# Two transformer layers with experts on eight cores: gates applied to token-major products, rotations moved, more blocks in fp16 parts, new order

**Trace summary.** The page is one execution under the profiler, slowest core; times in us unless marked ns, Lnnn a source line. Parts: engine busy times, 40 slices in busy tenths (PEclk is TensorE's granted clock), DMA queues, the critical chain, the costliest instruction groups (busy, mean ns, idle before and its releaser), DMA issues.

```text
span 180.4 us, 5097 instructions; the slowest of 8 cores (175.6 to 180.4 us)
## 1 busy us (share of the span) xinstructions
PE 165.7 (92%) x2073; PEld 110.4 (61%) x2073; DVE 144.4 (80%) x307; ACT 112.3 (62%) x178; POOL 94.8 (53%) x136
## 2 busy tenths in 40 slices
PE   8969789789889999799999999999999999999980
PEld 5746433343433655354645755567898899889980
DVE  7889999997999999769986998598739549593264
ACT  3221175656778767637989987999873755746400
POOL 6257908046050070502887689885547882765511
PEclk9978978996999999969999999999999999999998
DMA  5734221322601032002032000000000000001002
GB/s 148 176 99 98 74 47 35 116 60 89 117 5 62 28 64 75 18 0 88 3 65 93 2 0 5 5 0 4 0 4 0 5 0 5 0 29 33 0 0 58
DMA packets 12081, 7.70 MB, mean 43 GB/s; under 512 B 1929, under 2 KB 11914, under 8 KB 12058
## 3 DMA queue, kind: packets, MB, share of 16 engines
q1 hardware_dynamic: 11770, 7.06, 15.1%
q10 hardware_dynamic: 288, 0.33, 0.7%
HBM read 3.65 MB, written 0.52 MB: 23 GB/s over the span
## 4 chain that ended last, share of the span: by engine, by line
PE 65%; DVE 19%; ACT 5%; issue 5%; DMA 2%; POOL 2%; POOLq 0%; SPq 0%; DVEq 0%
PE psum L600 24%; PE psum L734 13%; DVE mx L914 10%; PE psum L689 5%; PE psum L674 4%; PE psum L717 4%; ACT pt L563 3%; PE psum L813 3%; PE psum L605 3%; DMA qk<-qs 2%; PE psum L789 2%; PE psum L756 2%; DVE qk L858 2%; DVE rot L897 2%; PE psum L633 1%
## 5 line engine op out<-in xcount | busy, mean ns | idle before, releaser
L563 ACT ACTIVATE pt<-psum 128x1024 f32<-128x1024 f32 (+1 forms) x64 | 56.6, 917 | 12.0 <-PE psum L717 11.3
L914 DVE TENSOR_REDUCE mx<-psum 128x4 bf16<-128x1024 f32 x32 | 37.4, 1219 | 1.9 <-PE psum L689 1.9
L917 DVE TENSOR_REDUCE mx<-psum 128x6 bf16<-128x768 f32 x32 | 29.6, 951 | 4.6 <-PE psum L689 4.6
L734 PE MATMUL psum<-pt,v 128*32 128x256 f32 (+1 forms) x512 | 32.2, 376 | 0.4 <-ACT pt L563 0.2
L504 POOL TENSOR_TENSOR cuts<-hid,cuts 128x512 f16<-128x512 f32 x22 | 24.9, 1161 | 14.2 <-ACT cuts L588 14.2
L979 DVE TENSOR_TENSOR hid<-hid,psum 128x1024 f32<-128x1024 f32 x16 | 19.2, 1218 | 14.0 <-ACT hid L579 11.5
L481 POOL TENSOR_TENSOR rstd<-ve,halfc 128x2 f32<-128x2 f32 (+1 forms) x12 | 9.8, 818 | 33.0 <-DVE ve L941 22.8
L475 POOL TENSOR_SCALAR_AFFINE_SELECT pt<-pt 128x512 f32<-128x512 f32 x32 | 20.1, 639 | 12.9 <-ACT pt L563 12.3
L689 PE MATMUL psum<-qk 31*128 31x128 f16 (+1 forms) x320 | 22.5, 249 | 2.5 <-DMA qk<-qs 1.1
L579 ACT ACTIVATE hid<-psum 128x1024 f32<-128x1024 f32 x16 | 16.4, 1022 | 12.7 <-POOL cuts L504 7.7
L600 PE MATMUL psum<-xs,w1s 128*128 128x256 f16 x192 | 23.0, 273 | 0.0
(11 more groups left out here) (114 smaller groups left out, 247.2 us busy)
## 6 DMA issues: line engine op xcount, KB each, us to landing
qk<-qs SPq DMA_DIRECT2D x24, 128.0 KB, 2.2
hid<-in_w SPq DMA_DIRECT2D x8, 128.0 KB, 2.7
w2s<-in_w SPq DMA_DIRECT2D x8, 128.0 KB, 3.4
xin<-in_x SPq DMA_DIRECT2D x4, 128.0 KB, 4.2
out<-z SPq DMA_DIRECT2D x4, 128.0 KB, 1.8
ropes<-in_rope SPq DMA_DIRECT2D x1, 256.0 KB, 4.0
pt<-in_w_a ACTq DMA_DIRECT2D x1, 192.0 KB, 4.2
pt<-in_w_b SPq DMA_DIRECT2D x1, 192.0 KB, 3.7
```

The source lines that it names most:

```text
L563: act.activation(pt[pt_at[at] % PT_SLOTS][:, :, 0:n], src, ACT.Exp, scale=SCALE).then_inc(a_free, 1)
L734: last = pe.matmul(ps[32 * j:32 * j + 32, start:T], v[u][:, kt, 2 * (J * (q // 2) + j) + q % 2, :], probs, start=kt == 0 and q % 2 == 0, s ...
L914: dve.tensor_reduce(mx[u][:, 1:3, heads], ps[:, :].rearrange("p (h t n) -> p t h n", t=TILES, h=2), AX.X, ALU.max).then_inc(d_free, 1)
L917: dve.tensor_reduce(mx[u][:, :, heads], blocks, AX.X, ALU.max).then_inc(d_free, 1)
```

**Timings so far.**

| | us |
|---|---|
| median of 3 runs | 180.9 (180.37 to 181.96) |
| profiled execution, slowest core | 182.08 |
| its span (core 2, first to last instruction) | 180.4 |
| spans of the eight cores | 175.6 to 180.4 |
| TensorE busy in the span | 165.7 (92%) |
| VectorE busy | 144.4 (80%) |
| ScalarE busy | 112.3 (62%) |
| GpSimd busy | 94.8 (53%) |

**Reference program.**

```python
# x: (32, 256, 128); 16 heads of 8; 8 experts of 256, two chosen per token
x = layernorm(x + attnA(x))          # stage A: qkv with bias, q and k rotated (rope), softmax over all keys, projection
h = x + attnB(norm(x) * ln1_w)       # stage B: causal attention, no rotation
n = norm(h) * ln2_w                  # stage M
probs = softmax(n @ router_w); rw, sel = top_k(probs, 2); rw = rw / rw.sum(-1)
y_all[e] = gelu(n @ w1[:, e]) @ w2[e]              # for each expert e
h = h + sum over the two chosen e of rw[e] * y_all[e]
out = layernorm(x + h)
```

**Change tried.**

- **Gates.** The steps `turn` and `gate` are gone, with the gates' fp16 parts, their transposed copy, the constant `picks` and its load, and the fp16 identity. `cut` and `down` wait for the gelu alone. Each `down` block is now a step with a bank of its own: the two experts' products for the two token tiles lie in four regions of 128 columns. VectorE reads each region and adds it, times the gate of its token and expert (a scalar of each partition), to `acc`: four instructions per block, 64 in all. The first adds to `x12`. The scale 1/64 of w2 is folded into the gates.
- **Parts.** `CUTS` holds fourteen of the sixteen blocks; only the last two of the last sequence stay in fp32.
- **Rotations.** For sequences 2 and 3, ScalarE reads `qk` from PSUM and adds the bias (four instructions of 256 columns per sequence), and GpSimd multiplies by `ropes` (two instructions of 512 columns per sequence). The constants of these two sequences' `qk` tiles are filled by GpSimd.
- **Order.** All steps stand in a new order, with eleven `W busy` for ten. Before, seven of them stand in stage A and three late in stage B; after, ten and one.

```diff
-CUTS = [(u, c) for u in range(UNITS) for c in range(UPS) if c < UPS - 1 - (u == UNITS - 1)]
+CUTS = [(u, c) for u in range(UNITS) for c in range(UPS) if u < UNITS - 1 or c < UPS - 2]
...
 ORDER = """
-W busy 0 | W load 0 | W split 0 | A pack 0 | W vals 0 | A in 0 | W busy 1 | W wide 0 | W split 1 | A qk 0 0 | A qk 0 1
...
+W vals 0 | A pack 0 | W split 0 | A in 0 | W split 1 | A qk 0 0 | A qk 0 1 | A in 1 | A pack 1 | W vals 1 | W busy 0
+W busy 1 | W bias 0 | W wide 0 | A in 2 | A in 3 | W busy 2 | A qk 1 0 | A qk 1 1 | W split 2 | W load 0 | A v 0
+W busy 3 | A max 0 0 | A max 0 1 | A v 1 | A v 2 | A qk 2 0 | A max 0 2 | W busy 4 | A max 0 3 | W busy 5 | A max 0 4
+A split 0 | W vals 2 | A qk 2 1 | A max 0 5 | A mt 0 0 | W busy 6 | A max 0 6 | W busy 7 | W load 1 | A split 1
+A max 0 7 | A xpb 0 | A exp 0 0 | A max 1 0 | W busy 8 | A mt 0 1 | A exp 0 1 | A max 1 1 | W load 2 | A exp 0 2
+A max 1 2 | A exp 0 3 | A max 1 3 | A qk 3 0 | A max 1 4 | A exp 0 4 | A split 2 | A pv 0 0 | A pack 2 | A max 1 5
+A exp 0 5 | A max 1 6 | A pv 0 1 | A max 1 7 | W load 3 | W vals 3 | A exp 0 6 | A qk 3 1 | A max 2 0 | A split 3
...
-M cut 3 1 | M down 2 2 | M up 3 2 | M down 2 3 | M down 3 0 | M up 3 3 | M down 3 1 | M down 3 2 | M down 3 3
-M end 2 | M end 3
...
+M down 2 2 | M cut 3 0 | M cut 3 1 | M down 2 3 | M up 3 2 | M route 3 | M up 3 3 | M down 3 0 | M down 3 1 | M end 2
+M down 3 2 | M down 3 3 | M tanh 3 | M end 3
 """
...
+                    if u >= 2:
+                        for w, value in enumerate((0.0, MSCALE)):
+                            twice = float(np.full(2, value, np.float16).view(np.float32)[0])
+                            pool.memset(qk[u][:, :, w, :].bitcast(f32), twice).then_inc(scaled[u], 1)
...
+                        if is_moved(("A", "qk", u, w)):
+                            pool.wait_ge(loaded["rope"], loads_of["rope"])
+                            pool.wait_ge(a_free, a_done("A", "qk", u, w))
+                            link(pool.tensor_tensor(rot[:, w, :, :], rot[:, w, :, :], ropes[:, :, :], ALU.mult))
+                        else:
+                            pool.wait_ge(d_free, d_done("A", "qk", u, w))
...
+                if (s, step) == ("A", "qk") and at in a_at:
+                    w = args[1]
+                    act.wait_ge(loaded["rope"], loads_of["rope"])
+                    act.wait_ge(parted[w], u)
+                    for k in range(2):
+                        last = act.activation(rot[:, w, k, :], ps[:, k * T:(k + 1) * T], ACT.Identity, bias=bcol[:, 2 * w + k:2 * w + k + 1])
+                    last.then_inc(a_free, 1)
...
                 if step == "cut":
                     c = args[1]
                     j = CUTS.index((u, c))
-                    act.wait_ge(d_free, d_done("M", "gate", u, c))
+                    act.wait_ge(a_free, a_done("M", "up", u, c))
...
-                if step == "turn":
-                    pe.wait_ge(gates_made, u + 1)
-                    banks_read(at)
-                    for i in range(TILES):
-                        last = pe.matmul(ps[0:2 * E, i * P:(i + 1) * P], gates[u][:, i, :, :].rearrange("p a e -> p (a e)"), idh[:, :], start=True, stop=True)
-                    last.then_inc(full, 1)
-                if step == "gate":
-                    c = args[1]
-                    if c == 0:
-                        pe.wait_ge(a_free, a_done("M", "turn", u))
-                    banks_read(at)
-                    for n in range(BLOCK_EXPERTS):
-                        last = pe.matmul(ps[:, n * T:(n + 1) * T], picks[:, BLOCK_EXPERTS * c + n, :], gates_t[u][:, :], start=True, stop=True)
-                    last.then_inc(full, 1)
...
+                    for n in range(BLOCK_EXPERTS):
+                        parts = range(n * UPS // BLOCK_EXPERTS, (n + 1) * UPS // BLOCK_EXPERTS)
...
                         for i in range(TILES):
+                            to = (n * TILES + i) * P
                             tokens = slice(i * P, (i + 1) * P)
...
+                            for k in parts:
+                                f, start, stop = UPS * c + k, k == parts[0], k == parts[-1]
+                                if (u, c) in CUTS:
+                                    last = three(ps[:, to:to + P], lambda a: h[:, a, k, tokens], lambda b: w2h[:, b, f, :], start=start, stop=stop)
+                                else:
+                                    last = pe.matmul(ps[:, to:to + P], h[:, k, tokens], w2s[:, f, :], start=start, stop=stop)
...
+                if step == "down":
+                    c = args[1]
+                    joined = 3 * (UPS * u + c)
+                    if c == 0:
+                        dve.wait_ge(x12_done, u + 1)
+                        dve.wait_ge(gates_made, u + 1)
+                    for n in range(BLOCK_EXPERTS):
+                        for i in range(TILES):
...
+                            e = BLOCK_EXPERTS * c + n
+                            to = (n * TILES + i) * P
+                            before_it = (x12 if (c, n) == (0, 0) else acc)[u][:, i, :]
+                            last = dve.scalar_tensor_tensor(acc[u][:, i, :], ps[:, to:to + P], gates[u][:, i, e:e + 1], before_it, ALU.mult, ALU.add)
...
-                if step == "gate":
-
-                    c = args[1]
-                    dve.wait_ge(a_free, a_done("M", "up", u, c))
-                    h = hid[(UPS * u + c) % HID_SLOTS][:, :, :].rearrange("p (e k) n -> p e k n", e=BLOCK_EXPERTS)
-                    gs = ps[:, :].rearrange("p (e n) -> p e n", e=BLOCK_EXPERTS).unsqueeze(2).to_broadcast([P, BLOCK_EXPERTS, UPS // BLOCK_EXPERTS, T])
-                    dve.tensor_tensor(h, h, gs, ALU.mult).then_inc(d_free, 1)
```

More of the change, by code:

```diff
@@ L22 @@
 NF = E * F // P
-CONSTS = 2 + 2
+CONSTS = 1 + 2
 HALF = H // 2
@@ L51 @@
[L51 to L80, removed]
@@ new lines @@
+B mask 2 1 | B mask 2 2 | B exp 1 0 | B max 2 1 | B max 2 2 | A z 3 | B pv 0 2 | B pv 0 3 | B exp 1 1 | B mask 2 3
+B max 2 3 | B exp 1 2 | B exp 1 3 | B ut 0 | B in 3 | B mask 2 4 | B exp 1 4 | B max 2 4 | B exp 1 5 | B pv 1 0
+B exp 1 6 | B mask 2 5 | B max 2 5 | B exp 1 7 | B qk 3 | B mask 2 6 | B mask 2 7 | B max 2 6 | B max 2 7 | W split 3
+B pv 1 1 | B mask 3 0 | B pv 1 2 | B pack 3 | B v 2 | B mt 2 0 | W split 4 | W busy 10 | B v 3 | B mask 3 1 | B ot 0
+B max 3 0 | B pv 1 3 | B max 3 1 | B mask 3 2 | B exp 2 0 | B max 3 2 | B exp 2 1 | B ut 1 | B mask 3 3 | B exp 2 2
@@ new lines @@
+B max 3 3 | B exp 2 3 | B mask 3 4 | B max 3 4 | B exp 2 4 | B proj 0 | B ot 1 | B mt 3 0 | B mask 3 5 | B mask 3 6
+B max 3 5 | B max 3 6 | B exp 2 5 | B pv 2 0 | B pv 2 1 | B exp 2 6 | B z 0 | B mask 3 7 | B exp 2 7 | B max 3 7
+B exp 3 0 | B proj 1 | M in 0 | B z 1 | B exp 3 1 | B pv 2 2 | B mt 3 1 | B pv 2 3 | B exp 3 2 | B exp 3 3
+M logits 0 | B ut 2 | B exp 3 4 | B exp 3 5 | B pv 3 0 | B ot 2 | M rank 0 | M in 1 | B exp 3 6 | B exp 3 7 | B pv 3 1
+M tanh 0 | B proj 2 | M rank 1 | M logits 1 | M up 0 0 | B pv 3 2 | M route 0 | M cut 0 0 | B pv 3 3 | B z 2
@@ new lines @@
+M up 0 1 | M up 0 2 | M in 2 | M cut 0 1 | M up 0 3 | M tanh 1 | B ut 3 | M rank 2 | M logits 2 | M down 0 0
+M cut 0 2 | B ot 3 | M cut 0 3 | M up 1 0 | M route 1 | M down 0 1 | B proj 3 | M cut 1 0 | B z 3 | M up 1 1
+M cut 1 1 | M up 1 2 | M down 0 2 | M down 0 3 | M down 1 0 | M cut 1 2 | M up 1 3 | M cut 1 3 | M in 3 | M down 1 1
+M rank 3 | M up 2 0 | M down 1 2 | M end 0 | M logits 3 | M cut 2 0 | M up 2 1 | M cut 2 1 | M up 2 2 | M cut 2 2
+M up 2 3 | M down 1 3 | M tanh 2 | M route 2 | M down 2 0 | M up 3 0 | M cut 2 3 | M down 2 1 | M end 1 | M up 3 1
@@ L950, in _ @@
                     four = ps[:, P:2 * P]
-                    half, gate = (ps[:, n * TILES * E:(n + 1) * TILES * E].rearrange("p (t e) -> p t e", e=E) for n in (2, 4))
+                    half = ps[:, 2 * TILES * E:3 * TILES * E].rearrange("p (t e) -> p t e", e=E)
                 if step == "rank":
```

126 lines of the change are left out of this document (66 added, 60 removed).

**Forecast.** VectorE was taken to bound the first third and TensorE the expert stage; 182.1 - 4.3 - 1.2 + 0.6 - 3.4 + 0.4 - 0.8 = 173.4, 172.2 against the median; predicted 172.0 us, range 168.0 to 177.5.

**Outcome.** The edit saved 4.4% of the run time.

The changed kernel takes 173.24 us (median; 172.66 to 175.54) against 180.63 for the kernel before beside it: a ratio of 0.9557, 95% interval 0.9469 to 0.9645. A second comparison gave 0.9567 (0.9534 to 0.9599). The kernel is faster by 4.4%, some 8 us. The forecast was 172.0, with a range of 168.0 to 177.5.

What follows compares the result with a forecast made beforehand.

Steps and rivals of the forecast that it cites:

- What bounds: VectorE bounds the first third, TensorE the expert stage; a microsecond off VectorE counts early, one off TensorE late.
- Gates (4.3 us off TensorE, 0.6 on at the end): Expert stage: spreading (3.9 us) and transposition (0.4) leave TensorE; four additions instead of two after the last product, +0.6.
- Three more blocks (1.2 us): Expert stage, TensorE: three fp32 `down` of 1.79 us become fp16 ones of 1.40, saving 3 x 0.39 = 1.2 us.
- The cover called thin: Expert stage: TensorE stays slowest by 0.4 us a block; otherwise each block costs what GpSimd is late by.
- Rotations (3.4 us off, 0.4 on): Stage A: four pairs of 0.86 us leave VectorE, 3.4 us; collisions with GpSimd's new products cost 0.4 in all.
- The last maxima: Stage A, a sign of being right: the last maxima come some 3 us earlier.
- Two signs named for being wrong: ScalarE's rotation waiting for GpSimd, and VectorE's maxima waiting for transfers of `qk`; no size given.
- a third, late low clock: A sign of being wrong: low-clock slices in the last third; no size given.
- Rival 3: Expert stage: order keeps only two buffers in flight, 14 blocks lose 11.8 us, 183.9 us; chance 0.05.
- Fillers (0.8 us): Late `W busy` go from three to one, 0.77 us each on TensorE; 0.8 of 1.5 us counted as gain.
- Rival 2: Low-clock stretches in stage A and B go with a fuller TensorE: up to 4.8 us more, 167.2 to 171; chance 0.10.
- Contention: GpSimd's new rotation products slow VectorE instructions with two SBUF inputs, four `z` and similar steps: 0.4 us in all.

Runs made afterwards that it cites:

- second comparison: The changed kernel, unaltered, run again beside the kernel before as reference for its neighbours: ratio 0.9567, median 174.33 us.
- second profile: Profile of the unaltered changed kernel, run again beside the kernel before: ratio 0.9567, median 174.33 us.
- gates alone: Kernel before with only the gates applied to the products; rotations on VectorE, 11 blocks in parts, order of the kernel before: ratio 0.9815.
- the three runs with further parts: Order of the kernel before, gates moved, against the kernel before: with fourteen blocks 0.9973, with moved rotations 0.9945, with both 1.0228.
- rotations back: Changed kernel with rotations and constants of sequences 2 and 3 back on VectorE: ratio 0.9843 to the kernel before.
- eleven blocks: Changed kernel with the last block of sequences 0, 1 and 2 back in fp32 products, without their cut steps: ratio 0.9663 to the kernel before.

**Why the prediction came out as it did.**

- **What bounds.** Confirmed from both sides: products put back on TensorE late cost 4.3 us for 3.9 counted, and rotations put back on VectorE early cost 5.0 for 3.4 counted, with some clock in it.
- **Gates (4.3 us off TensorE, 0.6 on at the end).** Right: 4.1 off and 0.6 to 0.8 on alone in the old order, the additions 342 ns for 340, the end 1.12 us for 0.48. The estimate of 0.26 us by the Trainium skill ("VectorE: DVE Perf Modes", section "The TRN2 errata") was low, and the measurement decides. That 340 met 342 so closely is partly luck: it was read from a normalisation out of SBUF, another operation and source.
- **Three more blocks (1.2 us).** The mechanism is right, the term is half of what the trace shows in the new order, 2.4. The cover called thin held there: on core 3 of the second profile no wait of TensorE shows from 116 us on.
- **Rotations (3.4 us off, 0.4 on).** In the stretch that the term was counted for it came out smaller: 41.8 to 42.7 us on seven cores for 44.0 to 44.5 on the four cores of before with the higher clock, about 2 for the 3.0. VectorE's time was taken to be the stage's time with nothing behind it, and now scores come late at times. The last maxima were to end some 3 us earlier: it is 0.9 on the pair above (58.14 to 57.21) and 2.0 on the slowest cores (61.3 to 59.3). Two signs named for being wrong did come, ScalarE's rotation waiting for GpSimd (3.1 us) and VectorE's maxima waiting for scores (0.8), and cost little; for a third, late low clock, see below. The prices beside it: ScalarE's rotation took 474 ns for the 384 of a copy, GpSimd's product 1267 for the 1440 taken.
- **The order.** The sum has no term for it: parts were priced as if they added up in any order. In the old order they give 1.0228, in the new 0.9567. The forecast came out because this order fits these parts; that it did was not derived. By itself the new order gains little, as the table at the end of this section shows: nothing in the two stretches where the parts act, and some 0.6 to 1.6 us between them (58.3 for the 58.9 to 59.9 of gates alone in the old order). Rival 3's mechanism, late remainders, is real, and happened in the old order at 2.9 us for three blocks.
- **Fillers (0.8 us).** The stretch from the last maximum of stage A to the table load, in which they stand, took 59.4 to 61.8 us before and 58.3 after. The last late filler, taken out later, changed nothing in it, so that the two before it are worth 0.8 is not shown; the order changed there too.
- **Clock.** Rival 2 did not come as a whole. The slowest core of the two profiles has 0.983 and 0.980 instead of 0.958, and that is part of the 5.2 us early on the slowest cores. In the first profile low stretches came late instead, where they cost: on core 7 the group of 12 products beginning at 149.22 took 1.75 us, and 1.47 at full clock. They stand on cores 4 to 7 alone and on no core of the second profile, so the kernel alone does not bring them; why they came was not tried. The two shifts nearly cancel on the slowest core, 5.2 for 3.8 early and 3.9 for 4.9 late, so the total came closer than its terms, which is luck.
- **Contention.** It was looked for at the rotations and came in the expert stage. VectorE's normalisation of two tiles, core 7 of after, beside GpSimd's remainders and then with GpSimd idle:

```profile
153.62 1.78 DVE L861 TENSOR_SCALAR z<-ya,mv,rstd 128x128 f32<-128x128 f32 x2
...
163.16 0.59 DVE L861 TENSOR_SCALAR z<-ya,mv,rstd 128x128 f32<-128x128 f32 x2
```

The same pair takes 1.78 us beside GpSimd and 0.59 alone, while the additions out of PSUM keep 334 to 352 ns throughout. The Trainium skill ("GPSIMD Engine Reference", section "Key points") has GpSimd contend with VectorE instructions of a 2-port mode or with two SBUF inputs. The trace agrees in that only the instruction out of SBUF is slowed; which mode it ran in no trace here shows. VectorE waits for TensorE afterwards, so no cost is seen; none was measured.

The stretches behind the point on the order, in us, as ranges over the cores of each profile. The old order is gates alone and the three runs with further parts; the new one is rotations back, eleven blocks, and the second profile of the changed kernel.

| stretch | parts | old order | new order |
|---|---|---|---|
| first to last maximum of stage A | rotations on VectorE | 44.0 to 46.8 | 46.1 to 49.3 |
| the same | two sequences' rotations moved | 46.3 to 49.2 | 41.5 to 44.9 |
| table load to the end | eleven blocks in parts | 54.1 to 54.3 | 54.4 |
| the same | fourteen blocks in parts | 57.0 to 59.5 | 52.0 |

The moved rotations and the three further blocks each lose time in the old order and gain it in the new one.

**What to carry to other kernels.**

Price a change of parts and a change of order apart: the same three parts came out 8 us below or 4 us above the kernel before by where their steps stood, and where the expert stage lost, no engine was full. The order by itself was worth little. Time taken off the fullest engine is not all gained where the next one is nearly as full: 3.5 us off VectorE shortened its stretch by about 2, with TensorE busy for 38.30 of 42 us. When whole times scatter by a microsecond, marks inside the trace on all cores can tell 0.1 us in a stage at full clock. A linear weight is cheapest where the tensor is smallest and its tokens lie on partitions: there it is a per-partition scalar, and a transposition, a spreading product and a wait go with it.

**What was not expected of the hardware.**

- After the 13 opening products, an idle time, two transpositions and another 1.02 us idle, TensorE's first real products ran at about half the rate on five of eight cores (six in 1.44 us instead of 0.81), while the stage's granted clock read 1.00. With a filler in front of them all eight cores ran at the full rate.
- On VectorE, the same operation on 128 columns out of PSUM took 342 ns with a per-partition scalar and 280 with a constant. On ScalarE, 256 columns out of PSUM took 474 ns as Identity with a per-partition bias and 384 as a plain copy; function and bias differ there together.
